# Transposes of the normalised group one output tile earlier in TensorE's order of the feed-forward stage

## The chip, the cores and the metric

The kernel runs on one NeuronCore of a Trainium2 chip. The metric is the device time of one execution in microseconds (us), the median of several runs. A core has TensorE (matrix products, PE in the profile; its weight loads are PEld), VectorE (DVE), ScalarE (ACT), GpSimd (POOL) and SyncE (SP, which issues the transfers). Each engine works through its own instructions in order, and engines meet at semaphores. Matrix products write to PSUM, and the other engines read them there.

## The reference

Two layers over x of shape [2, 2048, 256], in float32. Each layer normalises x and adds two branches to it:

```python
xn = _layernorm(x)
x = x + attention(xn, w_qkv, w_out) + ffn(xn, w1, b1, w2, b2)     # layer 0
xn = _layernorm(x)
x = x + rwkv(xn, ...) + mixture_of_experts(xn, ...)               # layer 1
```

- Layer 0: causal attention with 16 heads of 16 and rotary positions; its result times `w_out`. The feed-forward branch is `gelu(xn @ bw1.T + b1) @ bw2.T + b2` with 1024 hidden units, where `bw` is the sign of a weight times the mean magnitude of its row.
- Layer 1: a token shift with learned mixing, key, value and gate projections, a scan over time with a running maximum, an output projection; and a mixture of 8 experts of width 128 (top 2) with a shared expert of width 256.

## The kernel before

Five stages follow one another: `qkv_phase`, `attention_phase`, `ffn_phase`, `rwkv_phase`, `moe_phase`. The change is in `ffn_phase`, which lies between about 915 and 1120 us of the span. After it all engines meet before `rwkv_phase` begins.

`ffn_phase` takes the 4096 tokens as 8 groups of 512 (`G = 8`, `GT = 512`), each of 4 tiles of 128 tokens (`TG = 4`). For a group g the work is:

- hidden (TensorE, lines 1703 to 1713): 8 chunks of 128 hidden units, 4 products each of 512 columns, into two alternating PSUM buffers `hid_ps`. ScalarE applies the gelu to a chunk (L1670) and then, one chunk late, writes its scaled high part (L1678); VectorE computes the low part (L1617, called low below). ScalarE's order at the end of a group is gelu 7, high 6, high 7.
- output (TensorE, lines 1715 to 1731): for each of the 4 tiles two products of the attention result with `w_out` into `att_ps` (L1725) and 16 of the hidden parts with `w2` into `out_ps` (L1728). The last one raises `out_done`.
- sum (VectorE, lines 1621 to 1633): once `out_done` is there, scale `out_ps` (L1628), add `att_ps` (L1630), add both (L1633): the new x of the group.
- normalise (VectorE): statistics of the group (L245 to L253), reciprocal root (L261 to L272), and four instructions that write `ln_xn` (L277), of which the last raises `xn_done`.
- turn (TensorE, L333 to L338): waits for `xn_done` and does eight 128x128 transposes of `ln_xn` into the PSUM tile `ffn_turned`.
- ScalarE then copies `ffn_turned` to `ln_full` and `ln_hi` (L346, L347), VectorE computes `ln_lo` (L352), and SyncE stores all three for the next stage.

The engines run these over a rolling loop. In round m TensorE does hidden of group m, output of group m-1 and turn of group m-2, interleaved in four pieces: chunks 0 to 2 and tile 0, chunks 3 and 4 and tile 1, chunks 5 and 6 and tile 2, chunk 7 and tile 3. VectorE in round m does the sum of group m-2, `ln_lo` of group m-3, statistics of m-2, low of chunks 0 and 1 of group m, the rest of normalise of m-2, then low of chunks 2 to 7 of group m. In rounds 3 to 6 one or two reductions over the expert weights (L550 to L557) stand behind that. ScalarE does the gelus and high parts of group m and then L346 and L347 of group m-2. Rounds 0 to 7 have a new group; rounds 8 and 9 only drain. Group m-2 exists, and there is a turn, in rounds 2 to 9; in round 9 nothing but the turn is left for TensorE.

These waits are in the turn's way: VectorE's `xn_done` above all; `hi_done` and `lo_done` of the group before free `ffn_turned` earlier in the same round. GELUS = 4 gelu buffers tie gelu m to low m-4, and `hid_ps` ties chunk m to gelu m-2. The first half of tiles of an output waits until VectorE has read the same half of the group before (`sum_done`).

Of the kernel before, what the change touches and what calls it, by code (L numbers as in the profile page):

```python
# [595 lines left out]
def rolling(eng, step, depth=2, n=G):  # L596

    lead = depth - 1  # L600
    pairs = (n - lead) // 2

    def peeled(m):
        step([(m - k, (m - k) % 2, (m - k) // 2) if 0 <= m - k < n else None for k in range(depth)])

    for m in range(lead):
        peeled(m)
    with eng.Fori(0, pairs) as i:
        for r in range(2):
            at = [lead + r - k for k in range(depth)]  # L610
            step([(i * 2 + a, a % 2, i + a // 2) for a in at])
    for m in range(lead + 2 * pairs, n + lead):
        peeled(m)
# [811 lines left out]
def ffn_phase(nc, x_d, parts_d, o_d, den_d, rden_d, late_weights, feed, b2_d, w_out_d, expert_weights,  # L1425
# [14 lines left out]
    with ExitStack() as ctx:  # L1440
# [251 lines left out]
        @block.tensor  # L1692
        def _(pe):
            out_done.open(pe)
            hid_done.open(pe)
            ln.turn_done.open(pe)
            pe.wait_ge(set_done, 1)
            hid_scale.tensor(nc, pe, out_ps[0:1, 0, 0:P], out_ps[:, 0, P:P + 1], ident[:, :], ones[:, :])
            for k in range(KC):
                op = nc.tensor.matmul(att_ps[:, 0, k * P:(k + 1) * P], a2_wide[:, k], ident[:, :], start=True, stop=True)  # L1700
            op.then_inc(a2_done, 1)

            def hidden(g, slot, use, chunks):
                for m in chunks:
                    if m == 0:
                        pe.wait_ge(xp_in[slot], use * 32 + 32)
                    pe.wait_ge(gelu_done.sem, gelu_done.freed(g * FC + m, 2))
                    for k in range(KC):
                        for part in range(2):
                            op = nc.tensor.matmul(hid_ps[:, m % 2], w1T[:, k, m * P:(m + 1) * P],  # L1710
                                                  xp[:, slot, part, k], start=(k == 0 and part == 0),
                                                  stop=(k == KC - 1 and part == 1))
                    op.then_inc(hid_done.sem, 1)

            def output(g, slot, use, j):
                if j == 0:
                    pe.wait_ge(w_in, WLOADS)
                    pe.wait_ge(a2_kept, 1)
                    pe.wait_ge(att_done.sem, att_done.done(g))
                    pe.wait_ge(low_done.sem, low_done.done(g * FC + FC - 1))  # L1720
                if j % (TG // HALVES) == 0:
                    pe.wait_ge(sum_done.sem, sum_done.freed(g * HALVES + j // (TG // HALVES), HALVES))
                at = slice(j * P, (j + 1) * P)
                for k in range(KC):
                    nc.tensor.matmul(att_ps[:, j], att[:, slot, k, at], wo[:, k], start=(k == 0), stop=(k == KC - 1))  # L1725
                for m in range(FC):
                    for part in range(2):
                        op = nc.tensor.matmul(out_ps[:, j], hid[:, slot, part, m, at], w2T[:, m],  # L1728
                                              start=(m == 0 and part == 0), stop=(m == FC - 1 and part == 1))
                if j == TG - 1:  # L1730
                    op.then_inc(out_done.sem, 1)

            def step(at):
                new, mid, old = at

                for chunks, tile in (((0, 1, 2), 0), ((3, 4), 1), ((5, 6), 2), ((7,), 3)):
                    if new:
                        hidden(*new, chunks)
                    if old and tile == 3:
                        ln.turn(nc, pe, old[0], old[1], ident[:, :])  # L1740
                    if mid:
                        output(*mid, tile)

            rolling(pe, step, 3)


# [1025 lines left out]
```

## Time and profile before

| | |
|---|---|
| median of 3 runs | 1586.73 us (1579.82 to 1587.25) |
| profiled execution, its own time | 1586.73 us |
| its span | 1585.0 us |
| PE busy over the span | 1335.4 us (84%) |
| DVE busy | 1292.6 us (82%) |
| ACT busy | 989.8 us (62%) |
| POOL busy | 323.5 us (20%) |
| mean granted TensorE clock | 0.913 |
| feed-forward stage, 915 to 1120 us | PE 159.94, DVE 151.54, ACT 102.41 us busy, clock 0.90 |

The time of an execution is 1.73 us more than the span of the profiled one. Busy time adds up the instructions of an engine; what counts for the change is which wait ends last in this one stage, so the rows further down are nearly all from the timeline of the stage. There a row gives start and duration of one instruction or of several of a kind in a row, and in brackets how long the engine had been idle before it and what released it. TensorE's instructions are pipelined: the end of one row overlaps the start of the next, so the cost of a piece of its work is read from start to start.

### The profile page before, as it was taken

The numbers are of one execution on the slowest core, as the hardware profiler recorded it, in microseconds if no ns is written. First come the engines' busy times: TensorE is split into PE (matmuls) and PEld (weight loads), VectorE is DVE, ScalarE is ACT, GpSimd is POOL, SyncE is SP. The second block draws the span as 40 slices with busy tenths as digits, with TensorE's granted clock in tenths as the row PEclk, the third lists the DMA queues.
The fourth block names the chain that finished last, engine by engine and source line by source line (L and its number), as shares of the span: only waits on it lengthen the run. The fifth ranks groups of instructions, "written<-read, shape, count | busy, mean of one in ns | idle before, by whom it ended". The sixth has DMA issues, their size and how long they took to land. (4 is left out here: it accounts for less than half of the span.)

```text
span 1585.0 us, 27389 instructions
## 1 busy us (share of the span) xinstructions
PE 1335.4 (84%) x9558; PEld 607.2 (38%) x9558; DVE 1292.6 (82%) x2289; ACT 989.8 (62%) x1292; POOL 323.5 (20%) x574
## 2 busy tenths in 40 slices
PE   4786999999999999999999859996577666796776
PEld 2453323232332223233222127665243333584643
DVE  5897899999999999999999247997599993753656
ACT  3542556888888888888888946662565542363431
POOL 2210110201110020211101142320001673003434
PEclk9887788999999999999999979998788786998898
DMA  6885402421404242330420255953532455765545
GB/s 208 269 265 165 76 8 43 77 45 30 89 8 75 43 79 44 43 78 6 80 68 12 46 148 148 312 164 123 162 120 70 138 184 175 216 202 172 172 140 193
DMA packets 158520, 186.15 MB, mean 117 GB/s; under 512 B 18228, under 2 KB 134708, under 8 KB 157364
## 3 DMA queue, kind: packets, MB, share of 16 engines
q1 hardware_dynamic: 152248, 167.71, 39.1%
q0 software_dynamic: 6144, 16.79, 3.2%
q8 instruction: 74, 1.21, 0.3%
q14 instruction: 54, 0.44, 0.1%
HBM read 100.81 MB, written 83.36 MB: 116 GB/s over the span
## 5 line engine op out<-in xcount | busy, mean ns | idle before, releaser
L1293 DVE TENSOR_REDUCE att_m_part<-att_mx 128x1 f32<-128x512 f32 (+3 forms) x1152 | 680.6, 653 | 30.5 <-PE att_mx L1361 13.6
L1323 ACT ACTIVATE att_prob<-att_score,late_score_scale 128x1024 f32<-128x1024 f32 (+3 forms) x640 | 595.3, 987 | 165.8 <-PE att_score L1400 163.8
L1361 PE MATMUL att_mx<-early_kop,early_qop 48*128 48x512 f16 (+3 forms) x1280 | 354.7, 367 | 22.8 <-DVE att_neg_m L1272 5.8
L1383 PE MATMUL att_pv<-att_prob,early_v 128*32 128x512 f32 (+3 forms) x2560 | 304.3, 548 | 2.1 <-POOL att_prob L1260 2.0
L1400 PE MATMUL att_score<-early_qop,early_kop 50*128 50x512 f16 (+3 forms) x1280 | 253.1, 356 | 11.2 <-ACT att_prob L1323 10.1
L1361 PEld LDWEIGHTS att_mx<-early_kop,early_qop 48*128 48x128 f16 x1280 | 98.5, 94 | 374.1 <-DVE att_m_part L1293 346.7
L1260 POOL TENSOR_SCALAR_AFFINE_SELECT att_prob<-att_prob 128x256 f32<-128x256 f32 x256 | 102.9, 407 | 669.9 <-ACT att_prob L1323 669.1
L2146 PE MATMUL rwkv_prod<-rwkv_xm,late_mixT 128*128 128x512 f32 x192 | 100.1, 676 | 23.7 <-ACT rwkv_kvr L2109 12.5
L1400 PEld LDWEIGHTS att_score<-early_qop,early_kop 50*128 50x128 f16 x1280 | 72.1, 94 | 71.9 <-ACT att_prob L1323 56.0
L2368 POOL DMA_INDIRECT moe_yg<-results,routing_slot_i x64 | 65.3, 1021 | 166.6 <-DMA results<-moe_y 128.7
L1917 POOL DMA_INDIRECT rows<-rwkv_xs,routing_slot_i x64 | 66.6, 1040 | 129.2 <-DVE routing_slot_i L2008 99.7
L1367 PE MATMUL att_mx<-early_mask 64*128 64x64 f16 x1024 | 87.5, 194 | 0.0
L1670 ACT ACTIVATE ffn_gelu<-ffn_hid_ps,late_b,late_a 128x512 f32<-128x512 f32 x64 | 49.3, 777 | 57.7 <-PE ffn_hid_ps L1710 29.0
L1367 PEld LDWEIGHTS att_mx<-early_mask 64*128 64x128 f16 x1024 | 75.7, 99 | 21.8 <-issue 3.0
L1383 PEld LDWEIGHTS att_pv<-att_prob,early_v 128*32 128x32 f32 x2560 | 50.6, 108 | 72.8 <-issue 49.6
L1710 PE MATMUL ffn_hid_ps<-feed_xp,late_w1T 128*128 128x512 f16 x256 | 65.6, 397 | 9.1 <-ACT ffn_gelu L1670 8.8
L1617 DVE SCALAR_TENSOR_TENSOR ffn_hid<-ffn_gelu,late_hid_scale_scale,ffn_hid 128x512 f16<-128x512 f32 x64 | 58.5, 957 | 14.8 <-ACT ffn_hid L1678 14.8
L2146 PEld LDWEIGHTS rwkv_prod<-rwkv_xm,late_mixT 128*128 128x128 f32 x192 | 40.8, 218 | 75.2 <-issue 61.7
L1728 PE MATMUL ffn_out_ps<-late_w2T,ffn_hid 128*128 128x256 f16 x512 | 63.5, 279 | 0.0
L102 PE MATMUL moe_gate_ps<-moe_xh,moe_expert_p 128*128 128x256 f16 x276 | 42.2, 290 | 22.7 <-DVE moe_xh L2467 18.3
L2467 DVE TENSOR_TENSOR moe_xh<-moe_turn_ps,moe_xh 128x512 f16<-128x512 f32 x46 | 31.7, 690 | 35.3 <-ACT moe_xh L2554 30.4
L2157 PE MATMUL rwkv_out_ps<-late_mixT,rwkv_y 128*128 128x256 f32 x128 | 36.6, 437 | 24.0 <-issue 12.8
(257 smaller groups left out, 1780.6 us busy)
## 6 DMA issues: line engine op xcount, KB each, us to landing
moe_xt<-rows SPq DMA_DIRECT2D x46, 256.0 KB, 3.0
results<-moe_y SPq DMA_DIRECT2D x46, 256.0 KB
va<-qkv_v SPq DMA_DIRECT2D x8, 1024.0 KB, 6.3
early_v<-va SPq DMA_DIRECT2D x8, 1024.0 KB, 7.5
routing_xp<-parts SPq DMA_DIRECT2D x32, 256.0 KB
rows<-att_zeros SPq DMA_DIRECT2D x8, 864.0 KB, 6.2
early_kop<-qk SPq DMA_DIRECT2D x48, 128.0 KB, 4.7
early_qop<-qk SPq DMA_DIRECT2D x84, 64.0 KB, 5.9
```

The lines of the kernel that those rows point to most:

```text
L1260: nc.gpsimd.affine_select(out=at, in_=at, compare_op=ALU.is_ge, fill=0.0, base=0, pattern=[[0, 2], [1, P]], channel_multiplier=-1)\
L1293: nc.vector.tensor_reduce(cells[:, sides[0]:sides[-1] + 1, some], mx[:, banks[0]:banks[-1] + 1, 0:len(hps) * w].rearrange("p a (h w) -> p ...
L1323: nc.scalar.activation(prob[:, r % (PROBS * HP), :, n0:], score[:, r % 2, :, n0:], ACT.Exp, scale=late_weights.score_scale[:, 0:1])\
L1361: op = nc.tensor.matmul(bank[:, n * w:(n + 1) * w], qop[rows, slot, t, hp, i * P:(i + 1) * P], kop[rows, slot, hp, c * GT:c * GT + w], sta ...
L1367: op = nc.tensor.matmul(bank[:, at:at + HALF], mask[half, part * P:(part + 1) * P], mask[half, 2 * P:], start=False, stop=part == 1)
L1383: op = nc.tensor.matmul(pv[at, n0:], v[:, slot, j, at], prob[:, (st * HP + h // 2) % (PROBS * HP), h % 2, n0:], start=(j == 0), stop=(j == ...
L1400: op = nc.tensor.matmul(score[:, r % 2, hh, n0:], kop[rows, slot, hp, j * P:(j + 1) * P], qop[rows, slot, t, hp, n0:], start=True, stop=True)
L1710: op = nc.tensor.matmul(hid_ps[:, m % 2], w1T[:, k, m * P:(m + 1) * P], xp[:, slot, part, k], start=(k == 0 and part == 0), stop=(k == KC ...
L1728: op = nc.tensor.matmul(out_ps[:, j], hid[:, slot, part, m, at], w2T[:, m], start=(m == 0 and part == 0), stop=(m == FC - 1 and part == 1))
L1917: nc.gpsimd.indirect_dma_start(rows_d[part], bass.IndirectOffsetOnAxis(slot_i[:, k, j:j + 1], 0), xs[:, c % XP, i], None)\
L2146: op = nc.tensor.matmul(prod[:, (n * NO + o) % PRODS], wT[:, w, k, c * P:(c + 1) * P], xm[:, b, w, k], start=(k == 0), stop=(k == KC - 1))
L2368: nc.gpsimd.indirect_dma_start(yg[:, at, k], None, results_d[part], bass.IndirectOffsetOnAxis(slot_i[:, k, j:j + 1], 0))\
```

## The change

TensorE's program of a round calls the turn of group m-2 ahead of tile 2 of the output in place of ahead of tile 3. Nothing is added or removed, and no wait is changed; the eight transposes and the wait ahead of them stand one output tile and one hidden chunk earlier.

```diff
                 for chunks, tile in (((0, 1, 2), 0), ((3, 4), 1), ((5, 6), 2), ((7,), 3)):
                     if new:
                         hidden(*new, chunks)
-                    if old and tile == 3:
+                    if old and tile == 2:
                         ln.turn(nc, pe, old[0], old[1], ident[:, :])
                     if mid:
                         output(*mid, tile)
```

TensorE's order in the first of the two rounds of the loop body, from the last products of chunk 6 to those of tile 3 (`ffn_turned` is the turn, `ffn_att_ps` and `ffn_out_ps` are an output tile, `ffn_hid_ps` a hidden chunk; L333 is part of the turn's wait):

```order
 L1707 REGISTER_ALU
 L1710 MATMUL ffn_hid_ps<-feed_xp,late_w1T 128x512 x4
+L333 REGISTER_ALU
+L338 MATMUL ffn_turned<-feed_ident,ffn_ln_xn 128x128 x8
 L1722 REGISTER_ALU
 L1725 MATMUL ffn_att_ps<-ffn_wo,ffn_att 128x256 x2
```

```order
 L1707 REGISTER_ALU
 L1710 MATMUL ffn_hid_ps<-feed_xp,late_w1T 128x512 x4
-L333 REGISTER_ALU
-L338 MATMUL ffn_turned<-feed_ident,ffn_ln_xn 128x128 x8
 L1725 MATMUL ffn_att_ps<-ffn_wo,ffn_att 128x256 x2
 L1728 MATMUL ffn_out_ps<-late_w2T,ffn_hid 128x256 x16
```

The turn has moved from behind chunk 7 to behind chunk 6, so tile 2 and chunk 7 now stand behind its wait.

TensorE's order in round 8, which has no hidden chunks, tiles 1 to 3:

```order
 L1725 MATMUL ffn_att_ps<-ffn_wo,ffn_att 128x256 x2
 L1728 MATMUL ffn_out_ps<-late_w2T,ffn_hid 128x256 x16
+L338 MATMUL ffn_turned<-feed_ident,ffn_ln_xn 128x128 x8
 L1725 MATMUL ffn_att_ps<-ffn_wo,ffn_att 128x256 x2
 L1728 MATMUL ffn_out_ps<-late_w2T,ffn_hid 128x256 x16
-L338 MATMUL ffn_turned<-feed_ident,ffn_ln_xn 128x128 x8
 L1725 MATMUL ffn_att_ps<-ffn_wo,ffn_att 128x256 x2
 L1728 MATMUL ffn_out_ps<-late_w2T,ffn_hid 128x256 x16
```

Here tile 2 alone changes places with the turn. The orders of the other four engines are the same as before.

## Rows read from the trace of the kernel before

**Rows 1.** Windows by round (3 and 7): length, busy time by engine, clock, DMA share.
```profile
982.40:1001.70 19.30, 19.21 (x125) 13.57 (x124) 17.99 (x40) 13.32 (x19) 5.99 (x5) 1.00 1.09 307
...
1063.10:1081.20 18.10, 16.03 (x109) 12.01 (x108) 16.79 (x39) 9.66 (x15) 5.99 (x5) 1.00 0.30 102
```

**Rows 2.** TensorE's waits, 960 to 1120 us: total, times, longest.
```profile
PE ffn_att_ps L1725 <- DVE ffn_x L1630: 4.9, 4, 2.3
```

**Rows 3.** Timeline of round 2: start us, duration us, engine, line, operation.
```profile
969.16 1.89 PE L1710 MATMUL ffn_hid_ps<-feed_xp,late_w1T 128*128 128x512 f16 x8
...
970.23 0.78 ACT L1670 ACTIVATE ffn_gelu<-ffn_hid_ps,late_b,late_a 128x512 f32<-128x512 f32 x1 [1.85 <-PE ffn_hid_ps L1710]
...
975.23 1.03 PE L1725 MATMUL ffn_att_ps<-ffn_wo,ffn_att 128*128 128x256 f32 x4
...
975.79 1.38 DVE L277 TENSOR_SCALAR ffn_ln_xn<-ffn_x,ffn_ln_mv,ffn_ln_r 128x256 f32<-128x256 f32 x4
...
977.84 1.03 PE L1710 MATMUL ffn_hid_ps<-feed_xp,late_w1T 128*128 128x512 f16 x4
...
978.70 1.04 PE L338 MATMUL ffn_turned<-feed_ident,ffn_ln_xn 128*128 128x128 f32 x8
...
979.22 0.77 ACT L1670 ACTIVATE ffn_gelu<-ffn_hid_ps,late_b,late_a 128x512 f32<-128x512 f32 x1
...
979.57 1.03 PE L1725 MATMUL ffn_att_ps<-ffn_wo,ffn_att 128*128 128x256 f32 x4
...
980.63 1.41 DVE L1617 SCALAR_TENSOR_TENSOR ffn_hid<-ffn_gelu,late_hid_scale_scale,ffn_hid 128x512 f16<-128x512 f32 x2 [0.53 <-ACT ffn_hid L1678]
...
982.38 0.69 DVE L1628 TENSOR_TENSOR ffn_scaled<-ffn_out_ps,ffn_a_row 128x512 f32<-128x512 f32 x1 [0.34 <-PE ffn_out_ps L1728]
```

**Rows 4.** Timeline of round 4: tile 2's first products, and the normalised group.
```profile
1012.19 1.03 PE L1725 MATMUL ffn_att_ps<-ffn_wo,ffn_att 128*128 128x256 f32 x4
...
1013.64 1.38 DVE L277 TENSOR_SCALAR ffn_ln_xn<-ffn_x,ffn_ln_mv,ffn_ln_r 128x256 f32<-128x256 f32 x4
```

**Rows 5.** Timeline of round 5.
```profile
1022.01 0.68 DVE L1628 TENSOR_TENSOR ffn_scaled<-ffn_out_ps,ffn_a_row 128x512 f32<-128x512 f32 x1
...
1032.12 1.03 PE L1725 MATMUL ffn_att_ps<-ffn_wo,ffn_att 128*128 128x256 f32 x4
...
1033.94 1.38 DVE L277 TENSOR_SCALAR ffn_ln_xn<-ffn_x,ffn_ln_mv,ffn_ln_r 128x256 f32<-128x256 f32 x4
...
1040.11 2.28 DVE L553 TENSOR_REDUCE experts_weights_top<-experts_expert_w 128x8 f32<-128x2048 f32 x1
...
1042.30 0.68 DVE L1628 TENSOR_TENSOR ffn_scaled<-ffn_out_ps,ffn_a_row 128x512 f32<-128x512 f32 x1
```

**Rows 6.** Timeline of rounds 8 and 9, and the next stage's start.
```profile
1082.64 1.10 PE L1725 MATMUL ffn_att_ps<-ffn_wo,ffn_att 128*128 128x256 f32 x4 [2.29 <-DVE ffn_x L1630]
...
1089.61 1.03 PE L1725 MATMUL ffn_att_ps<-ffn_wo,ffn_att 128*128 128x256 f32 x4
...
1090.43 1.38 DVE L277 TENSOR_SCALAR ffn_ln_xn<-ffn_x,ffn_ln_mv,ffn_ln_r 128x256 f32<-128x256 f32 x4
...
1095.91 0.69 DVE L1628 TENSOR_TENSOR ffn_scaled<-ffn_out_ps,ffn_a_row 128x512 f32<-128x512 f32 x1 [4.10 <-PE ffn_out_ps L1728]
...
1119.96 0.19 POOL L1905 MEMSET experts_ones<- 20x128 f32 x1 [46.94 <-POOLq L1440]
```

**Rows 7.** Timeline of TensorE behind two further idle times.
```profile
947.20 1.81 PE L1725 MATMUL ffn_att_ps<-ffn_wo,ffn_att 128*128 128x256 f32 x4 [1.88 <-DVE ffn_hid L1617]
...
951.55 1.89 PE L1710 MATMUL ffn_hid_ps<-feed_xp,late_w1T 128*128 128x512 f16 x8
...
1512.44 0.84 PE L102 MATMUL moe_gate_ps<-moe_xh,moe_expert_p 128*128 128x256 f16 x6 [2.54 <-issue]
```

**Rows 8.** Windows behind two of the idle times; the clock stands behind POOL's busy time.
```profile
1084.00:1087.40 3.40, 3.40 (x16) 2.51 (x15) 3.40 (x6) 0.00 (x0) 0.00 (x0) 0.50 0.43 144
1512.40:1515.80 3.40, 1.50 (x12) 1.09 (x12) 0.77 (x2) 1.27 (x4) 0.00 (x0) 1.00 0.14 39
```

## The prediction, made before the changed kernel ran

> **What bounds the kernel now.** I read the views in this order: the page for the span, the windows cut by round, TensorE's waits, and then the timeline of the feed-forward stage row by row, since the change only reorders TensorE there. The span is 1585.0 us and the profiled execution took 1586.73, which is also the median of the three runs. The sum below is made on that execution, so it needs no correction.
>
> The windows show that this stage has little slack. In round 3 (19.30 us) TensorE is busy 19.21 and VectorE 17.99; in round 7 (18.10 us) they are busy 16.03 and 16.79, at a clock of 1.00 [rows 1]. The two feed each other. TensorE's waits in the stage are few: the one for VectorE's reading of PSUM ahead of tile 0 comes to 4.9 us in 4 times [rows 2]. In round 2 VectorE waits 0.34 us for the last product of tile 3 before it starts the sum [rows 3]; in round 5 it starts the sum at 1042.30, when its own reduction has just ended, so there VectorE sets the pace [rows 5]. A delay on either side therefore matters when it reaches the start of VectorE's next sum. I call that start S, and the end of the four L277 instructions, which raises `xn_done`, x.
>
> **Where the turn would now stand, and what it would wait for.** The new place is where tile 2 starts today. In round 2 that is 975.23, while x is 975.79 + 1.38 = 977.17 [rows 3]: TensorE would come 1.9 us too early (2.0 with the release of 0.06 that I take below). Round 3 repeats this. In round 4 it is 1012.19 against 1013.64 + 1.38 = 1015.02, 2.8 us early [rows 4]; in round 5 it is 1032.12 against 1035.32, 3.2 us [rows 5], and rounds 6 and 7 repeat round 5. At the old place TensorE came after x (978.70 against 977.17), so today there is no wait. TensorE takes its products in order, so tile 2, chunk 7 and tile 3 stand still behind the wait. VectorE does not need them to reach x: from S to x it works on the sum, the statistics, low of chunks 0 and 1 and the root. So x keeps its distance from S, and the wait comes back each round at full size.
>
> **The cost of a round.** From x on, today and after:
> - Today chunk 7 is long done, and low of chunk 7 ends at 980.63 + 1.41 = 982.04, which is 4.87 us after x [rows 3]. The distance is the same 4.87 in rounds 3 to 7.
> - After, TensorE starts the turn at x + 0.06 (an estimate of the semaphore's way from VectorE to TensorE, the smallest term). The turn takes 979.57 - 978.70 = 0.87, tile 2 takes 977.84 - 975.23 = 2.61, then chunk 7 starts [rows 3]. From the start of a chunk behind which ScalarE waits to its gelu it is 970.23 - 969.16 = 1.07 [rows 3]. From gelu 7 to the end of low 7 it is 982.04 - 979.22 = 2.82, since gelu 7, high 6 and high 7 follow one another on ScalarE, and low 6 and low 7 on VectorE [rows 3]. Together 0.06 + 0.87 + 2.61 + 1.07 + 2.82 = 7.43 us after x.
>
> The difference is 7.43 - 4.87 = 2.56 us. In rounds 3 to 7 VectorE goes from low 7 to the expert reduction and the sum, or directly to the sum, without a wait, so all of it moves S: 5 x 2.56 = 12.8. In round 2 today's 0.34 of waiting is eaten up and 0.08 is given back, because VectorE's next instruction starts that much before the modelled end of the last one (1040.11 + 2.28 is 1042.39, and the sum starts at 1042.30 [rows 5]): 2.56 - 0.42 = 2.14.
>
> TensorE's own path in round 2 is almost as late. From the turn to VectorE's sum is 982.38 - 978.70 = 3.68 today, of which 0.87 is the turn and 2.81 tile 3 with the reading [rows 3]. After, it is 0.06 + 0.87 + 2.61 + 0.86 (chunk 7, 978.70 - 977.84) + 2.81 = 7.21 after x. Low 7 less the overlap is at 7.35, so VectorE decides by a hair.
>
> **Round 8.** There are no chunks. Tile 2 starts at 1089.61 and x is 1090.43 + 1.38 = 1091.81 [rows 6]. The next sum would start at x + 0.06 + 0.87 + 2.61 + 2.81 = 1098.16, today 1095.91 [rows 6]: 2.25. In round 9 the turn is all that is left, so nothing changes. The following stage starts at 1119.96 behind a meeting of all engines, where GpSimd had waited 46.94 us [rows 6], so nothing there can start sooner and the shift passes through whole. The waits alone give 12.8 + 2.14 + 2.25 = 17.2 us.
>
> **The clock.** Idle times of about this length have cost speed in this trace. Behind the idle 2.29 us before 1082.64 the granted clock is 0.50 (1.2 GHz in place of 2.4) from 1084.00 to 1087.40 [rows 8], and tiles 0 and 1 take 1089.61 - 1082.64 = 6.97 [rows 6] where twice 2.61 is 5.22: 1.75 lost. Behind the idle 1.88 us before 947.20 one tile takes 951.55 - 947.20 = 4.35 [rows 7]: 1.74 lost. But behind 2.54 idle before 1512.44 [rows 7] the clock stays 1.00 [rows 8], and today's waits for the sum in rounds 5 to 7, which are what is left of the 4.9 without the 2.29 and so under 1 us on average [rows 2], did not lower it (1.00 in round 7, [rows 1]). What follows the new waits (turn, tile 2, chunk 7) is the critical path, so a slow stretch costs in full. I take half of 1.75 for the two waits of 2.0 us, the whole for those of 2.8 and 3.2 (four), and the whole for round 8. There TensorE will have done tiles 0 and 1 at full speed and will wait some 4 us: S, at 1081.2 where round 7's window ends [rows 1], is 1.4 before tile 0, the two tiles take 5.2, and x is 10.6 after S [rows 6]. That is 1.75 + 4 x 1.75 + 1.75 = 10.5. The idle time of 2.29 before tile 0 of round 8 shrinks, because tile 3 of round 7 ends later. From low 7 to S and tile 0 is 7.35 + 1.42 after x, TensorE is free at about 7.0, and 1.75 of idle is left. I take the loss there as gone in four cases of five: -1.4. The clock term is then 9.1. Its bounds are 0 - 1.75 (no new wait costs speed, the old one is gone) and about 16 (each of seven waits costs 1.75 and some of them a second slow stretch).
>
> The Trainium skill ("TensorE: Matmul & The Clock Gate", section "Why this matters for your kernels") advises that TensorE not sit idle for more than about 3 us between bursts. By that rule alone only rounds 5 to 8 would lose speed, 4 x 1.75 = 7.0, less the 1.4: 1609 in place of 1613. The trace disagrees on the limit, since 1.88 and 2.29 us already lost it, so I go by the trace.
>
> **Sum.** 1586.7 + 17.2 + 9.1 = 1613.0.
>
> **Rivals.**
> - A, the waits cost what is summed, the clock nothing. For it: 2.54 us idle without a loss. Against: 1.88 and 2.29 with one, and most new waits are longer. 1586.7 + 17.2 - 1.75 = 1602.
> - B, the delay of chunk 7 does not reach VectorE (ScalarE or VectorE catch up), and only TensorE's path to `out_done` counts. Then a round lasts 1033.94 + 1.38 - 1022.01 = 13.31 (S to x, [rows 5]) + 7.21 = 20.5. Round 2 gets 2.0 longer, round 3 1.2 (from 19.3), rounds 4 and 5 0.2 each (from 20.3), round 6 nothing (20.8), round 7 2.4 (from 18.1), round 8 2.25: 8.3, with the clock's part 1595 to 1604. Against it: ScalarE and VectorE are in order, and today's order behind gelu 7 has no gap to catch up in but 0.53 us.
> - C, the wait is swallowed: TensorE already idles 2.6 us in three rounds for the sum [rows 2], and it merely waits earlier; the idle time before tile 0 of round 8 falls under what costs the clock, which gives 1.75 back. Not slower, 1585 to 1587. It would decide if the delay reached S in no round, that is if waits were under 1.6 us everywhere, or `xn_done` came earlier than the trace shows. The smallest wait is 1.9 and the rest is on a closed loop, so I give it little.
> - D, two slow stretches behind most waits: over 1620.
>
> **How the numbers follow.** Forecast 0.68, A 0.14, B 0.09, D 0.05, C and a shift of that size by the run's scatter 0.04. The predicted time is 1613. Its own range is 1606 to 1620; with A and part of B it is 1600 to 1620. About 0.5% (8 us) is what a measurement of this kernel tells from no change; the three runs spread by 7.4. So slower holds the forecast, A, D and nearly all of B: 0.96. Same has 0.03 (C and the low end of B), faster 0.01.
>
> **What would show it.** In the new trace the turn must be named as TensorE's wait for L277 in eight rounds, near 2 us twice, 2.8 once, 3.2 three times, 4 once and the long one of the last round. S to x must stay 13.3. From x to the end of low 7 must go from 4.87 to 7.4 or, with a slow clock, 8 to 9. The next stage must start near 1146 instead of 1119.96, and the time from there to the end must stay. The granted clock must read 0.50 behind most of the waits. I am wrong if the rounds grow by less than 2 us, if the clock stays at 1.00 throughout, or if the stages behind this one change their length by more than 3 us.

## The result, and the profile after

The changed kernel takes 1611.18 us (median of 4 executions, 1608.41 to 1613.1), the kernel before 1586.96 us in the same comparison: it is slower by 24.2 us, and the prediction was 1613.0. The estimated ratio is 1.0168, 95% interval 1.0144 to 1.0192, a little more than the quotient of these two medians (1.0153). The profiled execution of the changed kernel took 1613.26 us.

| | before | after |
|---|---|---|
| span of the profiled execution | 1585.0 | 1611.5 |
| VectorE's first sum of round 2 | 964.05 | 962.22 |
| start of the next stage | 1119.96 | 1142.32 |
| the stretch between these two | 155.91 | 180.10 |
| from there to the end of the span | 465.04 | 469.18 |
| PE, DVE, ACT busy | 1335.4, 1292.6, 989.8 | 1339.4, 1293.1, 990.3 |
| mean granted clock | 0.913 | 0.915 |

The engines do the same work. Of the 26.5 us by which the spans differ, 24.2 lie between the two marks, as idle time and slow clock. The stretch is the measure for all that follows: it has the turn's rounds and nothing else.

TensorE's waits of the kernel after, 940 to 1160 us (who waited for whom: total, times, longest):

```profile
PE ffn_turned L338 <- DVE ffn_ln_xn L277: 30.5, 8, 10.7
...
PE ffn_att_ps L1725 <- DVE ffn_x L1630: 4.2, 4, 1.6
```

There are eight waits for `xn_done` where there was one. Without the last (10.7, round 9, there before too) seven are left with 19.8 us. The wait for the sum has hardly changed [rows 2].

VectorE's first wait of 960 to 1120 us, of the kernel before and then of the kernel after:

```profile
DVE ffn_hid L1617 <- ACT ffn_hid L1678: 7.1, 14, 2.3
```

```profile
DVE ffn_hid L1617 <- ACT ffn_hid L1678: 27.2, 13, 4.8
```

This is where TensorE's wait comes out on the engine that sets the pace: VectorE waits 20 us more for the high parts of late chunks.

Timeline of round 2 after the change, to be read against [rows 3]:

```profile
973.96 1.38 DVE L277 TENSOR_SCALAR ffn_ln_xn<-ffn_x,ffn_ln_mv,ffn_ln_r 128x256 f32<-128x256 f32 x4
...
975.39 1.09 PE L338 MATMUL ffn_turned<-feed_ident,ffn_ln_xn 128*128 128x128 f32 x8 [1.83 <-DVE ffn_ln_xn L277]
...
978.93 1.03 PE L1710 MATMUL ffn_hid_ps<-feed_xp,late_w1T 128*128 128x512 f16 x4
...
980.00 0.78 ACT L1670 ACTIVATE ffn_gelu<-ffn_hid_ps,late_b,late_a 128x512 f32<-128x512 f32 x1 [2.52 <-PE ffn_hid_ps L1710]
...
981.42 1.41 DVE L1617 SCALAR_TENSOR_TENSOR ffn_hid<-ffn_gelu,late_hid_scale_scale,ffn_hid 128x512 f16<-128x512 f32 x2 [3.15 <-ACT ffn_hid L1678]
...
982.75 0.68 DVE L1628 TENSOR_TENSOR ffn_scaled<-ffn_out_ps,ffn_a_row 128x512 f32<-128x512 f32 x1
```

`xn_done` comes at x = 973.96 + 1.38 = 975.34. The turn starts 0.05 later, chunk 7 at x + 3.59, its gelu at x + 4.66, and low 7 ends at 982.83, x + 7.49. The wait of 0.53 ahead of low 6 has become 3.15.

Round 5 after the change, to be read against [rows 5]:

```profile
1041.21 1.38 DVE L277 TENSOR_SCALAR ffn_ln_xn<-ffn_x,ffn_ln_mv,ffn_ln_r 128x256 f32<-128x256 f32 x4
...
1042.65 1.63 PE L338 MATMUL ffn_turned<-feed_ident,ffn_ln_xn 128*128 128x128 f32 x8 [3.09 <-DVE ffn_ln_xn L277]
...
1044.08 1.91 PE L1725 MATMUL ffn_att_ps<-ffn_wo,ffn_att 128*128 128x256 f32 x4
...
1047.87 1.03 PE L1710 MATMUL ffn_hid_ps<-feed_xp,late_w1T 128*128 128x512 f16 x4
...
1050.35 1.41 DVE L1617 SCALAR_TENSOR_TENSOR ffn_hid<-ffn_gelu,late_hid_scale_scale,ffn_hid 128x512 f16<-128x512 f32 x2 [4.83 <-ACT ffn_hid L1678]
```

The same path, with a slow stretch in it: four products of L1725 take 1.91 where they take 1.03, and chunk 7 starts at x + 5.28. Low 7 ends at 1051.76, x + 9.17.

Round 8 after, against [rows 6]:

```profile
1108.77 1.38 DVE L277 TENSOR_SCALAR ffn_ln_xn<-ffn_x,ffn_ln_mv,ffn_ln_r 128x256 f32<-128x256 f32 x4
...
1110.20 1.09 PE L338 MATMUL ffn_turned<-feed_ident,ffn_ln_xn 128*128 128x128 f32 x8 [3.76 <-DVE ffn_ln_xn L277]
...
1111.13 1.74 PE L1725 MATMUL ffn_att_ps<-ffn_wo,ffn_att 128*128 128x256 f32 x4
...
1112.66 2.92 PE L1728 MATMUL ffn_out_ps<-late_w2T,ffn_hid 128*128 128x256 f16 x16
1115.42 1.03 PE L1725 MATMUL ffn_att_ps<-ffn_wo,ffn_att 128*128 128x256 f32 x4
...
1118.23 0.69 DVE L1628 TENSOR_TENSOR ffn_scaled<-ffn_out_ps,ffn_a_row 128x512 f32<-128x512 f32 x1 [8.09 <-PE ffn_out_ps L1728]
```

Tile 2 takes 1115.42 - 1111.13 = 4.29 instead of 2.61.

Windows by round of the kernel after (rounds 2, 4, 5, 8; length, busy time by engine, then the granted clock behind POOL's):

```profile
962.22:982.75 20.53, 18.61 (x122) 13.10 (x120) 16.42 (x38) 11.74 (x17) 5.99 (x5) 1.00 0.56 164
...
1004.70:1029.29 24.59, 21.02 (x124) 14.14 (x123) 18.97 (x41) 13.50 (x20) 5.99 (x5) 0.93 0.75 242
1029.29:1053.88 24.59, 20.55 (x121) 14.16 (x120) 18.97 (x41) 12.52 (x19) 5.99 (x5) 0.93 0.53 171
...
1099.56:1118.23 18.67, 13.45 (x88) 10.70 (x88) 9.88 (x31) 2.98 (x4) 0.00 (x0) 0.91 0.32 112
```

A clock of 0.93 or 0.91 is the mean of a round in which a part ran at half speed. TensorE, busy 19.21 of 19.30 us in round 3 before [rows 1], now idles in every round. Measured from one sum to the next (all runs of this study; the stretch adds the tail from the last sum to the next stage, 23.9 to 24.3 everywhere):

| round | 2 | 3 | 4 | 5 | 6 | 7 | 8 | stretch |
|---|---|---|---|---|---|---|---|---|
| before | 18.33 | 19.33 | 20.30 | 20.29 | 20.83 | 18.09 | 14.69 | 155.9 |
| after | 20.53 | 21.95 | 24.59 | 24.59 | 24.96 | 20.72 | 18.67 | 180.1 |
| idle time filled | 20.52 | 21.92 | 22.91 | 22.92 | 23.45 | 20.71 | 16.99 | 173.6 |
| chunk 7 ahead of the wait | 19.53 | 19.74 | 20.30 | 20.28 | 20.82 | 19.72 | 19.69 | 164.4 |
| turn ahead of tile 1 | 26.99 | 28.46 | 28.88 | 29.78 | 29.11 | 27.16 | 21.45 | 215.9 |
| turn behind tile 3 | 17.88 | 20.36 | 20.41 | 20.29 | 20.83 | 18.20 | 12.15 | 154.2 |
| early in round 8 alone | 18.34 | 19.31 | 20.38 | 20.29 | 20.84 | 18.08 | 18.68 | 159.9 |
| early, normalise first | 19.23 | 20.63 | 21.62 | 21.61 | 22.16 | 19.42 | 19.92 | 168.7 |
| 6 gelu buffers, turn as before | 18.34 | 18.95 | 19.90 | 19.39 | 19.94 | 17.28 | 14.39 | 152.2 |
| 6 buffers, turn last in round 8 | 18.34 | 18.96 | 19.59 | 19.41 | 19.92 | 17.28 | 12.16 | 149.7 |
| after, again (1) | 20.52 | 21.94 | 24.59 | 24.60 | 25.07 | 20.73 | 18.67 | 180.2 |
| after, again (2) | 20.53 | 21.94 | 22.92 | 25.79 | 25.13 | 22.05 | 18.68 | 181.1 |

### The profile page after: what moved, and what is told of

It reads as the page before. It is cut to its first block and busy times, and to the rows that moved or that the text cites. A ratio compares the mean times of both kernels' runs of the same rounds, so it can differ in the third digit from the quotient of the medians.

```text
span 1611.5 us, 27389 instructions
## 1 busy us (share of the span) xinstructions
PE 1339.4 (83%) x9558; PEld 607.6 (38%) x9558; DVE 1293.1 (80%) x2289; ACT 990.3 (61%) x1292; POOL 321.8 (20%) x574
## 5 line engine op out<-in xcount | busy, mean ns | idle before, releaser
L1400 PE MATMUL att_score<-early_qop,early_kop 50*128 50x512 f16 (+3 forms) x1280 | 253.2, 357 | 10.7 <-ACT att_prob L1323 9.6
L1617 DVE SCALAR_TENSOR_TENSOR ffn_hid<-ffn_gelu,late_hid_scale_scale,ffn_hid 128x512 f16<-128x512 f32 x64 | 59.0, 964 | 33.8 <-ACT ffn_hid L1678 33.8
L1728 PEld LDWEIGHTS ffn_out_ps<-late_w2T,ffn_hid 128*128 128x128 f16 x512 | 51.5, 101 | 11.5 <-issue 0.8
```

The lines of the kernel that those rows point to most:

```text
L1400: op = nc.tensor.matmul(score[:, r % 2, hh, n0:], kop[rows, slot, hp, j * P:(j + 1) * P], qop[rows, slot, t, hp, n0:], start=True, stop=True)
```

## The experiments

My theory: the loop from one sum to the next runs VectorE (S to x), then TensorE's turn, tile 2 and chunk 7, ScalarE's gelu 7, high 6 and high 7, and VectorE's low 6 and 7; what stands between the turn's wait and chunk 7 is paid each round, and slow clock behind the wait comes on top. The rivals are that only TensorE's stall counts, that the extra in rounds 4 to 6 is no clock, and that the place is bad by itself.

**Fill the idle time.** Of the changed kernel:

```diff
+            def fill(g, slot, use, j, count):
+                pe.wait_ge(sum_done.sem, sum_done.freed(g * HALVES + j // (TG // HALVES), HALVES))
+                at = slice(j * P, (j + 1) * P)
+                for _ in range(count):
+                    for k in range(KC):
+                        nc.tensor.matmul(att_ps[:, j], att[:, slot, k, at], wo[:, k], start=(k == 0), stop=(k == KC - 1))
...
+                    if old and mid and tile == 2:
+                        fill(*mid, tile, 2 if new else 4)
                     if old and tile == 2:
                         ln.turn(nc, pe, old[0], old[1], ident[:, :])
```

> The changed order, with TensorE doing tile 2's first products (L1725) over again ahead of the turn: twice in rounds 2 to 7 (1.74 us of work) and four times in round 8 (3.5 us). The real products follow and overwrite them, so only idle time is filled. Theory (a third of the loss is the slow clock behind the new waits): the granted clock stays at 1.00 in rounds 2 to 8, the time from x to the end of low 7 is 7.5 us in every round instead of 9.2 in rounds 4 to 6, and the stretch from VectorE's first sum of round 2 to the next stage's start shrinks from 180.1 us to about 173; the whole kernel takes 1604. Rival (the extra 1.7 us in rounds 4 to 6 and 8 has another cause, such as PSUM or transfers): the stretch stays at 180 and the kernel at 1611.

Measured: stretch 173.6, ratio to before 1.0132 (1.0094 to 1.0169). The windows of rounds 2, 5 and 8:

```profile
960.16:980.68 20.52, 20.34 (x130) 14.61 (x128) 16.40 (x39) 11.74 (x17) 5.99 (x5) 1.00 0.57 168
1025.51:1048.43 22.92, 20.62 (x129) 14.53 (x128) 18.98 (x41) 12.52 (x19) 5.98 (x5) 1.00 0.58 184
1092.59:1109.58 16.99, 15.23 (x104) 12.77 (x104) 9.87 (x31) 2.99 (x4) 0.00 (x0) 1.00 0.36 124
```

More work, and 6.5 us less. The filling is not complete: ahead of the turn 1.33 to 1.36 us of idle time are left in rounds 4 to 7 and 0.29 in round 8, and these did not lower the clock. The clock is 1.00 in all three, rounds 4, 5 and 8 are each 1.67 or 1.68 shorter than in the changed kernel, and those that had lost no clock (2, 3, 7) are the same to 0.03. So the slow clock cost 6.5 us, and the waits with what stands behind them the rest, 17.7. The rival falls. The ratio of whole runs points the same way, but its interval overlaps that of the changed kernel, so the verdict rests on the trace.

**Chunk 7 ahead of the wait.** Of the changed kernel:

```diff
-                for chunks, tile in (((0, 1, 2), 0), ((3, 4), 1), ((5, 6), 2), ((7,), 3)):
+                for chunks, tile in (((0, 1, 2), 0), ((3, 4), 1), ((5, 6, 7), 2), ((), 3)):
```

> The changed order, but chunk 7 of the hidden products goes ahead of the turn's wait (chunks 5, 6 and 7, turn, tile 2, tile 3). Theory (the loss in a round comes because chunk 7, and through gelu 7, high 6, high 7 VectorE's low 6 and low 7, stand behind the wait): x to the end of low 7 returns to about 4.9 us, only TensorE's own path of 6.4 us from x to the next sum is left, and the stretch from the first sum of round 2 to the next stage is 155.9 + 1.2 (round 2) + 0.4 (round 3) + 0 (rounds 4 to 6) + 1.6 (round 7) + 2.25 (round 8) = 161.4 us, up to 168 where the clock falls; the kernel takes 1592 to 1599. Rival (chunk 7 does not matter, the stall of TensorE counts in full): the stretch stays near 173 to 180 us and the kernel at 1604 or above.

Measured: stretch 164.4, ratio 1.0081 (1.0054 to 1.0108), median 1596.00 us. Round 5:

```profile
1035.15 1.38 DVE L277 TENSOR_SCALAR ffn_ln_xn<-ffn_x,ffn_ln_mv,ffn_ln_r 128x256 f32<-128x256 f32 x4
...
1036.59 1.10 PE L338 MATMUL ffn_turned<-feed_ident,ffn_ln_xn 128*128 128x128 f32 x8 [1.39 <-DVE ffn_ln_xn L277]
...
1039.99 1.41 DVE L1617 SCALAR_TENSOR_TENSOR ffn_hid<-ffn_gelu,late_hid_scale_scale,ffn_hid 128x512 f16<-128x512 f32 x2 [0.53 <-ACT ffn_hid L1678]
```

TensorE still waits 1.39 us, but low 7 ends 4.87 after x (1041.40 - 1036.53), and rounds 4 to 6 are those of before to 0.02. Rounds 2, 3 and 7 cost 1.20, 0.41 and 1.63, as expected from TensorE's own path. Round 8 costs 5.0, where the changed kernel costs 4.0, since there the clock was slow over the turn and most of tile 2. Of the 20.2 us that the change costs outside round 8, 3.2 are left; the rest, with some 4.9 of slow clock in it, hangs on chunk 7 standing behind the wait. The rival falls.

**The turn ahead of tile 1.** `tile == 1` in place of `tile == 2`.

> The turn one place earlier still, ahead of tile 1. Theory (x keeps its distance from S, all that stands behind the turn is added to the loop): tile 1 (2.61) and chunks 5 and 6 (1.73) join what follows x, so x to the end of low 7 is 7.5 + 4.34 = 11.8 us without a slow clock, each of rounds 2 to 7 is 6.5 to 7 us longer than before the change, round 8 is 4.9 longer, together 46; the stretch is 202 us, and 214 to 226 with a slow clock behind each wait of some 7.6 us. The kernel takes 1645 to 1657. Rival (the loss has saturated, since VectorE bounds the rounds anyway): the kernel stays below 1625.

Measured: stretch 215.9, ratio 1.0392 (1.0345 to 1.0438), median 1648.45 us. TensorE in round 5:

```profile
1059.43 1.97 PE L338 MATMUL ffn_turned<-feed_ident,ffn_ln_xn 128*128 128x128 f32 x8 [7.41 <-DVE ffn_ln_xn L277]
1061.19 1.91 PE L1725 MATMUL ffn_att_ps<-ffn_wo,ffn_att 128*128 128x256 f32 x4
1062.90 2.78 PE L1728 MATMUL ffn_out_ps<-late_w2T,ffn_hid 128*128 128x256 f16 x16
```

S to x stays at 13.30 in rounds 3 to 6 (13.09 in round 2), and x to the end of low 7 is 13.2 to 14.4: 11.8 and a slow clock of 1.3 to 2.5. The loss has not saturated. One more tile and two more chunks between wait and chunk 7 cost another 36 us.

**The turn behind tile 3.** The call moved below `output(*mid, tile)` with `tile == 3`, of the kernel before.

> The turn one place later than before the change, behind tile 3. Theory (only a wait for x costs, and before there is none): nothing more is to be had but that out_done comes 0.87 us earlier in round 8, and up to 0.34 in round 2; ScalarE waits for the turn before L346, which it did not before, so gelu 0 of the next round comes some 1.2 us later, and that is mostly covered. The stretch is 154 to 158 us against 155.9, the kernel 1585 to 1589. Rival (each place that the turn is moved back is worth what a place forward costs, or half of it): the kernel gains 10 us or more.

Measured: stretch 154.2, ratio 1.0009 (0.9984 to 1.0034). The sum came out, its parts did not. Round 3 costs 1.03 more: ScalarE waits for the turn ahead of L346, so gelu 0 comes later, and TensorE's third chunk waits for it. That was less covered than I had written. The start of round 3:

```profile
979.42 1.02 ACT L346 COPY ffn_ln_full<-ffn_turned 128x1024 f32<-128x1024 f32 x1 [1.26 <-PE ffn_turned L338]
...
982.08 1.04 PE L1710 MATMUL ffn_hid_ps<-feed_xp,late_w1T 128*128 128x512 f16 x4 [1.03 <-ACT ffn_gelu L1670]
```

Round 8 gains 2.54, where I had 0.87 for tile 3 standing ahead of the turn. TensorE in round 8:

```profile
1078.65 1.04 PE L338 MATMUL ffn_turned<-feed_ident,ffn_ln_xn 128*128 128x128 f32 x8
1080.42 1.10 PE L1725 MATMUL ffn_att_ps<-ffn_wo,ffn_att 128*128 128x256 f32 x4 [0.73 <-DVE ffn_x L1630]
1081.36 1.91 PE L1728 MATMUL ffn_out_ps<-late_w2T,ffn_hid 128*128 128x256 f16 x16
```

The idle time ahead of tile 0 is 0.73 instead of 2.29 [rows 6] and tile 0 runs at full speed. How much of the 2.54 is clock and how much is place depends on which is changed first: with the slow tiles in it the place is worth 0.87 and the clock then 1.67, but with 6 gelu buffers, where the clock held, round 8 lasts 14.39 with the turn at its old place and 12.16 with the turn last, so there the place is worth 2.23 and the clock, 14.69 - 14.39, only 0.3. At the old place the turn waits for x anyway, and that hides most of what the slow tiles cost. Against the rival: a place later is worth 1.7 us of the stretch and nothing that can be measured in the whole time, where a place earlier cost 24 us.

**Early in round 8 alone.** Of the kernel before, `tile == (3 if new else 2)`.

> The turn is moved in round 8 alone (no hidden chunks there); rounds 2 to 7 keep the order from before the change. Theory: rounds 2 to 7 are as before (S to S 18.3, 19.3, 20.3, 20.3, 20.8, 18.1), round 8 lasts 14.7 + 2.25 = 16.9 us, or up to 18.7 where the clock falls behind the wait; the stretch from the first sum of round 2 to the next stage is 158.2 to 160 us against 155.9, the kernel 1586 to 1591. Rival (the wait in the drain is hidden by ScalarE's and VectorE's tail): 156, no difference.

This experiment, the next three and the two repeats ran on another chip than the four above, and the kernel before took 1593.24 us there. The whole times in their expectations start from the 1586.7 of the first profile, so only ratios and stretches are compared.

Measured: stretch 159.9, ratio 1.0019 (0.9997 to 1.0041), so the whole time is inconclusive. In the trace rounds 2 to 7 are as before to 0.08, and round 8 is 3.99 longer, the same as in the changed kernel (3.98). The parts of the change add up. Here too the clock fell behind the wait:

```profile
1088.72 1.32 PE L338 MATMUL ffn_turned<-feed_ident,ffn_ln_xn 128*128 128x128 f32 x8 [3.76 <-DVE ffn_ln_xn L277]
1089.85 1.91 PE L1725 MATMUL ffn_att_ps<-ffn_wo,ffn_att 128*128 128x256 f32 x4
```

**Early, but normalise first.** Of the changed kernel, with the 6 buffers of the next experiment:

```diff
-                if new:
-                    low(*new, range(0, 2))
                 if old:
                     dve.wait_ge(rows_out[old[1]], old[2] * 16 + 16)
                     ln.normalise(nc, dve, old[0], old[1], x1[:, old[1]])
                 if new:
-                    low(*new, range(2, FC))
+                    low(*new, range(FC))
```

> The turn stands early, as in the changed kernel, but VectorE finishes normalise ahead of low of chunks 0 and 1, and ScalarE has 6 gelu buffers in place of 4 so that it does not stall for those. Theory (the early place costs only because x comes 2 to 3 us after TensorE): S to x falls from 13.3 to 10.9 us, TensorE's wait for L277 is 0 in rounds 2 and 3, 0.4 in round 4 and 0.8 in rounds 5 to 7, the clock stays at 1.00 in them, each of those rounds lasts at most 0.2 us more than before the change, and only round 8 keeps its 2.25 to 4. The stretch is 158.8 to 160.5 us against 180.1 of the changed kernel, the whole 1588 to 1592. Rival (the place itself is bad, because the eight transposes delay tile 2 and chunk 7 whenever x comes): the rounds stay 1.7 us or more above those before the change, the stretch above 166.

Measured: stretch 168.7, ratio 1.0097 (1.0065 to 1.0128). My number missed, and the rival's mark of 166 was passed, but not by its mechanism. Low 7 ends 7.5 us after x, as in the changed kernel, and S to x is 12.0 where I had written 10.9. By the loop a round then costs (12.0 - 13.3) + (7.5 - 4.87) = 1.3 more than before, and rounds 3 to 7 cost 1.30 to 1.33.

The 1.3 us by which x came earlier have come off the 2.6. But TensorE still waited for x (0.53 and 0.56 us in rounds 2 and 3, 1.76 to 1.81 in rounds 4 to 7, where I had written 0, 0.4 and 0.8), so a round with the turn early and no wait at all was not seen, and what the place costs by itself is not shown here. The run with chunk 7 ahead of the wait speaks against the rival: there the turn also stands ahead of tile 2, and rounds 4 to 6 cost nothing. Against its own control, the kernel with 6 buffers and the turn at its old place (next experiment), this kernel's stretch is 16.5 us longer and rounds 5 to 7 are 2.1 to 2.2 longer: (12.0 - 13.3) + (7.5 - 3.97) = 2.2. Round 8 took a longer slow stretch (it costs 5.2 in place of 4.0).

Most of the missing 1.1 of x stands in VectorE's and GpSimd's rows of round 5:

```profile
1029.47 2.36 POOL L1590 TENSOR_TENSOR ffn_att<-ffn_o,ffn_rd 128x1024 f32<-128x1024 f32 x1 [16.52 <-DVE ffn_x L1633]
...
1031.78 2.78 POOL L1592 TENSOR_TENSOR ffn_xb<-ffn_xin,ffn_b 128x256 f32<-128x256 f32 x4
...
1032.65 0.57 DVE L261 TENSOR_SCALAR ffn_ln_guess<-ffn_ln_ve 128x4 int32<-128x4 int32 x1
1033.25 0.65 DVE L264 TENSOR_SCALAR ffn_ln_r<-ffn_ln_guess 128x4 f32<-128x4 f32 x1
1033.94 0.64 DVE L267 SCALAR_TENSOR_TENSOR ffn_ln_nt<-ffn_ln_r 128x4 f32<-128x4 f32 x1
...
1034.61 0.16 DVE L270 TENSOR_TENSOR ffn_ln_nt<-ffn_ln_nt,ffn_ln_ve 128x4 f32<-128x4 f32 x1
```

Until GpSimd is done at 1034.56, these small instructions of VectorE take 0.57 to 0.65; the next take 0.16. Normalise has moved into GpSimd's time, where low 0 and 1 stood before. That GpSimd is the cause is argued from this coincidence.

**Six gelu buffers.** Of the kernel before; ScalarE's write and the two reads take the same index:

```diff
-    GELUS = 4
+    GELUS = 6
...
-                    act.wait_ge(low_done.sem, low_done.freed(c, GELUS))
-                    nc.scalar.activation(gelu[:, m % GELUS], hid_ps[:, m % 2], ACT.Gelu, ...
+                    act.wait_ge(low_done.sem, low_done.freed(c, 4 if slot == 0 and m < 4 else GELUS))
+                    nc.scalar.activation(gelu[:, (m + 2 * slot) % GELUS], hid_ps[:, m % 2], ACT.Gelu, ...
```

> The kernel before the change with 6 gelu buffers in place of 4, the turn at its old place. It is the control for the run with normalise first, and asks what paces rounds 4 to 7. Theory (VectorE's low 5 and low 6 wait 0.19 and 0.53 us because gelu 6 waits for low 2): x to the end of low 7 falls from 4.87 to about 4.15 in rounds 4 to 7, by 0.4 in round 3 and by nothing in round 2; the stretch is 152.6 us against 155.9, or 151 where the shorter idle time ahead of tile 0 of round 8 also spares the clock. The kernel takes 1582 to 1584. Rival (TensorE paces these rounds): no change, 155.9.

Measured: stretch 152.2, ratio 0.9985 (0.9963 to 1.0007). Low 7 ends 3.97 after x in rounds 4 to 7, and the six lows run without a gap. VectorE from round 4 into round 5:

```profile
1016.63 4.06 DVE L1617 SCALAR_TENSOR_TENSOR ffn_hid<-ffn_gelu,late_hid_scale_scale,ffn_hid 128x512 f16<-128x512 f32 x6
1020.61 2.28 DVE L553 TENSOR_REDUCE experts_weights_top<-experts_expert_w 128x8 f32<-128x2048 f32 x1
1022.80 0.68 DVE L1628 TENSOR_TENSOR ffn_scaled<-ffn_out_ps,ffn_a_row 128x512 f32<-128x512 f32 x1
```

Rounds 5 to 7 are 0.81 to 0.90 shorter. Round 4 gains only 0.40, since x comes 13.82 after S there instead of 13.31. So VectorE, with the gaps that the gelu buffers put into it, paces these rounds. The 3.7 us are seen in the trace, not beyond doubt in the whole time.

**Buffers, and the turn last in round 8.**

> The kernel before the change with 6 gelu buffers and, in round 8 alone, the turn behind tile 3. Theory: 3.2 us from the buffers, 0.87 from out_done of the last group coming ahead of the turn, and 1.7 from a clock that does not fall in round 8: the stretch is 150 to 151 us against 155.9, the kernel about 1580 to 1582. Rival: the idle time moves elsewhere in the drain and the stretch stays above 153.

Measured: stretch 149.7, median 1587.39 us against 1593.24 for the kernel before in the same comparison, ratio 0.9975 (0.9953 to 0.9997). It is faster than the kernel before, if only just beyond the interval. The idle time ahead of tile 0 of round 8 is 1.47 and the clock holds.

**The changed kernel twice more.**

> The changed kernel once more, profiled. Theory (whether a wait costs clock depends on how it falls, so it is partly chance): x to the end of low 7 is 7.5 us in every round without a slow stretch and 9.0 to 9.2 in the others; the waits of 3.1 us in rounds 4 to 7 cost it mostly but not in the same rounds as the first time (4, 5 and 6), those of 1.8 us in rounds 2 and 3 seldom. The stretch is 173.5 to 184 us, in steps of some 1.7. Rival (the slow stretches are tied to the place in the program): again rounds 4, 5, 6 and 8 and 180.1 us.

> As again1, another execution. Theory: a third pattern of slow rounds, stretch 173.5 to 184 us. Rival: again rounds 4, 5, 6 and 8 and 180.1 us.

Measured: stretches 180.2 and 181.1, so in the stage the loss came back: 24.3 and 25.2 us. The whole times were 1609.42 and 1610.29, single executions, against 1593.64 for the kernel before in that comparison (1587.90 to 1599.07): only 16 and 17 us more, where the first comparison had 24.2. The stage carries the argument, and the loss of the whole kernel is known less well than the interval of one comparison says. Rounds 5 and 6 of the second, with their clock:

```profile
1026.28:1052.07 25.79, 21.75 (x121) 14.97 (x120) 18.99 (x41) 12.53 (x19) 5.99 (x5) 0.87 0.51 168
1052.07:1077.20 25.13, 21.08 (x123) 14.15 (x121) 19.52 (x40) 13.05 (x20) 5.99 (x5) 0.93 0.39 127
```

The first shows the pattern of the first profile (slow in rounds 4, 5, 6 and 8), the second another: nothing in round 4, a longer slow stretch in round 5, then rounds 6, 7 and 8. In the three executions the waits of 1.83 and 1.87 us of rounds 2 and 3 never cost speed, those of 3.1 us in rounds 4 to 7 did in nine cases of twelve, and that of 3.75 us in round 8 did in all three. The rival came out exactly in the first repeat and failed in the second; the theory's third pattern was not seen, only a second. Which waits of 3.1 us pay varies, yet three of four did each time.

## Why the prediction was right, and where it was not

- **Where the wait arises.** Right. Forecast 2.0, 2.0, 2.8, 3.2, 3.2, 3.2 and about 4; the trace has 1.83, 1.87, 3.06, 3.09, 3.11, 3.08 and 3.76. S to x stayed at 13.3. Most of the differences are 0.17 us of counting: I took the time to where tile 2 would start, and the profile counts idle time from the modelled end of the products before, which lies that much later (in round 2 before, 973.50 + 1.89 = 975.39 for chunk 6, and tile 2 starts at 975.23). In round 4 the wait is longer than forecast because TensorE's tile 0 starts 1.46 us after S where it started 1.81 after it.
- **The cost of a round.** Right in mechanism and size. The term was 2.56 (7.43 for 4.87 us from x to the end of low 7); measured where the clock held it is 2.62 (7.49). The largest part was the turn, which takes 0.93 to tile 2's start behind an idle time where I had 0.87. Round 2: 2.14 forecast, 2.20 measured. Putting chunk 7 ahead of the wait took it away, so rival B falls.
- **Round 8.** Waits alone 2.25 forecast; 2.30 measured where the idle time was filled (16.99 - 14.69). The waits come to 17.7 us, against 17.2.
- **The clock.** Right that it falls and what a fall costs (1.75 taken; 1.68, 1.67 and 1.51 in rounds 4 to 6, 1.68 in round 8), wrong in how often. I gave rounds 2 and 3 half a fall each and round 7 a whole one, and none of the three fell in this execution: 10.5 forecast, 6.5 measured. Four waits of seven are "most", but barely. Rival A, no loss at all, is out, and so is D. The Trainium skill ("TensorE: Matmul & The Clock Gate", section "Why this matters for your kernels") advises against idle gaps of TensorE of more than about 3 us between bursts of products. This fits the rounds of the changed kernel better than my halves for the short waits: 1.83 and 1.87 held, most of 3.1 fell. As a limit it does not hold, since in the kernel before 1.88 us [rows 7] and 2.29 us [rows 6] were enough.
- **A step that was wrong.** I took 1.4 us off because tile 0 of round 8 would no longer run slowly. After the change round 8 is paced by x, which VectorE reaches 10.59 after S whatever TensorE does, and the 2.25 was taken against a time (1095.91 [rows 6]) that had the slow tiles in it, so it was already what is left. Nothing was to be subtracted. Before the change, too, the slow tiles cost the round only some 0.3: with 6 gelu buffers, where the clock held, it lasts 14.39 against 14.69. Rival A's time was too low by the same mistake. It hid part of the excess in the clock term (9.1 against 6.5 instead of 10.5 against 6.5).
- **Rival C** (swallowed) would have needed a wait with slack behind it. There is such slack in rounds 4 to 6, but on TensorE's path to `out_done`, not on chunk 7's.
- **Outside the stretch.** I expected the other stages to keep their time to 3 us, and had named a larger change behind this one as a sign of being wrong. By its letter the sign came up: the part behind took 469.2 for 465.0 us, and the stages ahead 962.2 for 964.1; with 24.2 this makes the 26.5 by which the spans differ. Nothing ties it to the change: the part ahead takes 958.0 to 964.1 in the nine profiles with 4 gelu buffers, which have the same code there, the part behind 462.6 to 473.5 in all twelve, and the kernel before was timed at 1579.8 to 1599.1. What in the last stages varies stays open. So 1611.2, or the profiled 1613.26, for 1613.0 is in part luck: the stretch gained 24.2 where I had 26.3, and the scatter outside it gave 2.3 back.

## What to carry to other kernels

Ahead of moving an instruction with a wait earlier in an in-order queue, compare the time at which the engine reaches the new place with the time at which the awaited value exists; if it is early, the price is not the stall but the longest loop that now passes through what stands behind it (here a single chunk of four products that another engine needed). Put ahead of such a wait whatever others wait for, and behind it what can come late. If a stall of TensorE can't be avoided, a little redundant work in it can be cheaper than the idle time, as it was in this stage, because the clock then held.

## What the runs showed of the hardware

- Filling idle time with products that are thrown away made the stage 6.5 us faster. The clock fell in these rounds only behind idle time, but nearly the same idle time does not always pay: 2.29 us ahead of tile 0 of round 8 did in the kernel before, and 2.27 us at the same place did not in the run that is early in round 8 alone. There tile 0 takes 2.68 us and TensorE is early enough at the turn to wait 3.76:

```profile
1079.51 1.10 PE L1725 MATMUL ffn_att_ps<-ffn_wo,ffn_att 128*128 128x256 f32 x4 [2.27 <-DVE ffn_x L1630]
...
1082.19 1.03 PE L1725 MATMUL ffn_att_ps<-ffn_wo,ffn_att 128*128 128x256 f32 x4
```

- VectorE's small instructions (4 columns) take 0.16 or 0.17 us where GpSimd does nothing (all of round 8). While GpSimd works, some of them take 0.57 to 0.69 (L261, and L264 and L267 where they still fall into its time), but L253 only 0.23 beside the same L1592. A low part (L1617) takes 0.68 alone (six in 4.06) and 1.2 (two in 2.42) beside GpSimd's L1592. In the other direction, L1592's four take 3.68 us beside such lows, and 2.78 where normalise stands there. Round 5 of the kernel before:

```profile
1028.22 3.68 POOL L1592 TENSOR_TENSOR ffn_xb<-ffn_xin,ffn_b 128x256 f32<-128x256 f32 x4
...
1028.74 0.23 DVE L253 TENSOR_SCALAR ffn_ln_ve<-ffn_ln_mv 128x4 f32<-128x4 f32 x1
1028.89 2.42 DVE L1617 SCALAR_TENSOR_TENSOR ffn_hid<-ffn_gelu,late_hid_scale_scale,ffn_hid 128x512 f16<-128x512 f32 x2
...
1031.24 0.69 DVE L261 TENSOR_SCALAR ffn_ln_guess<-ffn_ln_ve 128x4 int32<-128x4 int32 x1
1031.96 0.17 DVE L264 TENSOR_SCALAR ffn_ln_r<-ffn_ln_guess 128x4 f32<-128x4 f32 x1
```

The Trainium skill ("SBUF — State Buffer", section "Who interferes with whom") says that a VectorE instruction with two SBUF inputs contends with a GpSimd instruction that reads SBUF. For L1617 (inputs `gelu` and `hid`, both in SBUF) the rows agree: each of the two takes about 0.5 us longer beside L1592. They do not tell whether the small instructions are slow for the same reason; no experiment moved them alone.
